# Second layer norm of a decoder block: application on ScalarE instead of VectorE, and three batches' moments with it

## The edit

`normalise2` moves from VectorE to ScalarE for all eight batches, as `scale * x + bias` with `bias = shift2 = -mean * rstd`, which one added VectorE operation forms for four batches at the end of `newton`. The moments of batches 5, 6 and 7 move from `bn_stats` and `bn_aggr` on VectorE to ScalarE: a pass with an accumulated sum, a pass of squares around the mean with an accumulated sum, and three operations on one column. `rsqrt2(1)` and `newton(1)` stand one tile later.

```diff
+        def normalise2(b):                                   # in the block of ScalarE
+            act.wait_ge(rs2_ok, b // HALF + 1)
...
+            act.activation(h2[:, b % 2, :], xs[:, b, :], ACT.Identity, scale=rs2[:, b:b + 1],
+                           bias=shift2[:, b:b + 1]).then_inc(h2_ok, 1)
+
+        def mean2(b):
+            j = 5 * (b - (B - 3))
+            act.wait_ge(x1_ok, N - B + b + 1)
+            act.activation(spare[:, :], xs[:, b, :], ACT.Identity, accum_out=total2[:, 0:1]).then_inc(moments_end, 1)
+            act.wait_ge(moments_end, j + 1)
+            act.activation(mv2[:, b, 0:1], total2[:, :], ACT.Copy, scale=1.0 / HID).then_inc(moments_end, 1)
+            act.activation(back2[:, :], total2[:, :], ACT.Copy, scale=-1.0 / HID).then_inc(moments_end, 1)
+
+        def variance2(b):
+            j = 5 * (b - (B - 3))
+            act.wait_ge(moments_end, j + 3)
+            act.activation(spare[:, :], xs[:, b, :], ACT.Square, bias=back2[:, 0:1],
+                           accum_out=square2[:, 0:1]).then_inc(moments_end, 1)
+            act.wait_ge(moments_end, j + 4)
+            act.activation(mv2[:, b, 1:2], square2[:, :], ACT.Copy, scale=1.0 / HID).then_inc(moments_end, 1)
...
+        normalise2(0)                                        # order of ScalarE
         copy_qrT(N - 1)
         copy_query(0)
         exp_s(N - 1)
         copy_o(N - 2)
         widen(N - 2)
+        normalise2(1)
         xexp(0)
...
         copy_vT(0)
+        normalise2(2)
         copy_xt(0, 1)
         xexp(3)
+        mean2(B - 3)
         copy_xt(0, 2)
         xexp(4)
+        variance2(B - 3)
         copy_query(2)
+        mean2(B - 2)
+        variance2(B - 2)
         copy_xt(0, 3)
         xexp(5)
-        rsqrt2(1)
+        mean2(B - 1)
+        variance2(B - 1)
+        normalise2(3)
         copy_vT(1)
         copy_mix(0)
         copy_xt(1, 0)
         xexp(6)
+        rsqrt2(1)
...
             if s < END:
                 copy_query(s + 1)
+            if s + 2 < B:
+                normalise2(s + 2)
...
+            dve.scalar_tensor_tensor(out=shift2[:, of], in0=mv2[:, of, 0], scalar=-1.0, in1=rs2[:, of], op0=ALU.mult,
+                                     op1=ALU.mult).then_inc(rs2_ok, 1)      # end of newton(g), VectorE
...
-        normalise2(0)                                        # order of VectorE
         decay_q(N - 1)
         join(N - 2)
         softmax_s(N - 1)
-        normalise2(1)
...
-        moments(B - 3)
         xsum(1)
         residual(N - 2)
-        normalise2(2)
         xmax(3)
         xsum(2)
-        moments(B - 2)
         xmax(4)
         xsum(3)
         residual(N - 1)
-        moments(B - 1)
-        variance(1)
         xmax(5)
         xsum(4)
-        normalise2(3)
         xmax(6)
         xsum(5)
-        newton(1)
+        variance(1)
         xmax(7)
         xsum(6)
+        newton(1)
...
-            if s + 2 < B:
-                normalise2(s + 2)
```

More of the change, by code:

```diff
@@ L218, in program @@
     rs2 = sb("rs2", [P, B])
+    shift2 = sb("shift2", [P, B])
+    total2 = sb("total2", [P, 1])
+    back2 = sb("back2", [P, 1])
+    square2 = sb("square2", [P, 1])
     st3 = sb("st3", [P, 6])
@@ L262, in program @@
     kbd = at("kbd", [P, 2, XP, XK], WOH)
+    spare = at("spare", [P, HID], WOH + 2 * KB)
     vbd = at("vbd", [P, XG, XK], WOH + 4 * KB)
@@ L398, in program @@
     moments2 = sem("moments2")
+    moments_end = sem("moments_end")
     ve2_ok = sem("ve2_ok")
@@ L1151, in rsqrt2 @@
             act.activation(y2[:, of], ln2[:, of], ACT.Exp, scale=-0.5).then_inc(y2_ok, 1)
+        def normalise2(b):
+            act.wait_ge(rs2_ok, b // HALF + 1)
+            if b == 0:
+                act.wait_ge(q_ps, N)
+            if b >= 2:
+                act.wait_ge(qx_ps, b - 1)
+            act.activation(h2[:, b % 2, :], xs[:, b, :], ACT.Identity, scale=rs2[:, b:b + 1],
[14 more added lines that the diff above has]
+            act.activation(mv2[:, b, 1:2], square2[:, :], ACT.Copy, scale=1.0 / HID).then_inc(moments_end, 1)
         def copy_query(b):
@@ L1576, in variance @@
             of = slice(g * HALF, (g + 1) * HALF)
-            dve.wait_ge(moments2, 2 * (HALF * g + HALF))
+            if g == 0:
+                dve.wait_ge(moments2, 2 * HALF)
+            else:
+                dve.wait_ge(moments2, 2 * (B - 3))
+                dve.wait_ge(moments_end, 15)
             dve.tensor_scalar(ve2[:, of], mv2[:, of, 1], EPS, None, ALU.add).then_inc(ve2_ok, 1)
@@ L1583, in newton @@
             dve.tensor_tensor(nt2[:, of], y2[:, of], y2[:, of], ALU.mult).then_inc(newton2, 1)
-            dve.wait_ge(newton2, 3 * g + 1)
+            dve.wait_ge(newton2, 4 * g + 1)
             dve.tensor_tensor(nt2[:, of], nt2[:, of], ve2[:, of], ALU.mult).then_inc(newton2, 1)
-            dve.wait_ge(newton2, 3 * g + 2)
+            dve.wait_ge(newton2, 4 * g + 2)
             dve.tensor_scalar(nt2[:, of], nt2[:, of], -0.5, 1.5, ALU.mult, ALU.add).then_inc(newton2, 1)
[L1588 to L1598, removed]
+            dve.wait_ge(newton2, 4 * g + 3)
+            dve.tensor_tensor(rs2[:, of], y2[:, of], nt2[:, of], ALU.mult).then_inc(newton2, 1)
+            dve.wait_ge(newton2, 4 * g + 4)
+            dve.scalar_tensor_tensor(out=shift2[:, of], in0=mv2[:, of, 0], scalar=-1.0, in1=rs2[:, of], op0=ALU.mult,
+                                     op1=ALU.mult).then_inc(rs2_ok, 1)
         def context_bias():
```

## What the kernel has to compute

```python
def _layernorm(x, axis=-1, eps=1e-05):
    m = jnp.mean(x, axis=axis, keepdims=True)
    v = jnp.var(x, axis=axis, keepdims=True)
    return (x - m) / jnp.sqrt(v + eps)
...
    x = x + _L0_attn_ref(_layernorm(x, axis=-1), L0_attn_Wq, ...)       # 32 heads, linear and sliding-window attention
    x = x + _L0_xattn_ref(_layernorm(x, axis=-1), ctx_4096, ctx_4096, ...)  # 16 heads of 8, 32 projected keys
    x = x + _L0_ffn_ref(_layernorm(x, axis=-1), L0_ffn_A_w, ...)        # 64 gated experts of rank 8, top 16
```

## The kernel as it stood

| | |
|---|---|
| time, median of 3 runs | 862.43 us (860.49 to 862.96) |
| the profiled execution: own time, span | 860.61 us, 858.7 us |
| TensorE matmuls busy | 828.0 us (96%) |
| VectorE busy | 654.8 us (76%) |
| ScalarE busy | 521.3 us (61%) |
| GpSimd busy | 561.1 us (65%) |
| mean granted TensorE clock | 0.996 |

### Its profile

One profiled execution on the slowest core, in us unless ns is written; L12 is line 12 of the kernel. 1 busy time (PEld: TensorE's weight loads), 2 busy tenths in 40 slices (PEclk: granted clock), 3 DMA queues, 4 the chain that ended last, 5 costly groups with the idle time before them and its releaser, 6 DMA issues. The chain is left out here.

```text
span 858.7 us, 15560 instructions
## 1 busy us (share of the span) xinstructions
PE 828.0 (96%) x5032; PEld 683.5 (80%) x5032; DVE 654.8 (76%) x1284; ACT 521.3 (61%) x1376; POOL 561.1 (65%) x563
## 2 busy tenths in 40 slices
PE   6899999999999999999999999999999998899998
PEld 5888888888888888888888888888887874356666
DVE  7777777778777877787778777867777889888874
ACT  4656575657565656565656565656566544777672
POOL 4748676768585858586767676767677662655551
PEclk9999999999999999999999999999999999999999
DMA  9320011001100110011001100110001000000001
GB/s 285 108 87 26 26 37 37 26 25 38 39 26 25 38 38 26 26 37 38 25 25 39 37 26 25 40 36 25 27 25 38 14 0 1 1 1 14 25 15 48
DMA packets 26928, 31.69 MB, mean 37 GB/s; under 512 B 2640, under 2 KB 15440, under 8 KB 26848
## 3 DMA queue, kind: packets, MB, share of 16 engines
q1 hardware_dynamic: 26848, 30.69, 11.8%
HBM read 28.59 MB, written 2.10 MB: 36 GB/s over the span
## 5 line engine op out<-in xcount | busy, mean ns | idle before, releaser
L1896 POOL TENSOR_TENSOR qr<-qs,cst 128x512 f32<-128x512 f32 x64 | 83.1, 1299 | 144.3 <-ACT qs L1111 144.3
L1111 ACT ACTIVATE qs<-bank 128x512 f32<-128x512 f32 x64 | 38.3, 599 | 119.1 <-PE bank L604 119.1
L602 PE MATMUL bank<-wq_hi,hT_hi 128*128 128x512 f32 x256 | 109.7, 429 | 0.0
L1119 ACT ACTIVATE eq<-qs,qmx 128x128 f32<-128x128 f32 x256 | 99.8, 399 | 14.1 <-DVE qmx L1510 14.1
L671 PE MATMUL bank<-wo_hi,oF 128*128 128x512 f32 x256 | 104.0, 406 | 0.0
L604 PE MATMUL bank<-wq_hi,hT_lo 128*128 128x512 f32 x256 | 100.8, 394 | 0.0
L672 PE MATMUL bank<-wo_lo,oF 128*128 128x512 f32 x256 | 100.6, 393 | 0.0
L603 PE MATMUL bank<-wq_lo,hT_hi 128*128 128x512 f32 x256 | 99.9, 390 | 0.0
L1510 DVE TENSOR_REDUCE qmx<-qs 128x4 f32<-128x512 f32 x64 | 43.8, 684 | 72.6 <-ACT qs L1111 72.5
L1889 POOL TENSOR_TENSOR qswap<-qs,cst 128x256 f32<-128x256 f32 x128 | 91.7, 738 | 0.0
L563 PE MATMUL bank<-wkv_hi,hT_hi 128*128 128x256 f32 x256 | 86.7, 338 | 2.1 <-DVE hT_lo L1460 1.1
(11 more groups left out here) (232 smaller groups left out, 2325.0 us busy)
## 6 DMA issues: line engine op xcount, KB each, us to landing
raw<-in_Wq SPq DMA_DIRECT2D x32, 256.0 KB, 2.8
raw<-in_Wo SPq DMA_DIRECT2D x32, 256.0 KB, 2.7
xs<-in_x SPq DMA_DIRECT2D x8, 256.0 KB, 5.9
raw<-in_Wk SPq DMA_DIRECT2D x16, 128.0 KB, 2.4
raw<-in_Wv SPq DMA_DIRECT2D x16, 128.0 KB, 2.7
ctx_sb<-in_ctxT SPq DMA_DIRECT2D x4, 512.0 KB, 8.3
out_x<-fin SPq DMA_DIRECT2D x7, 256.0 KB, 2.0
raw<-in_AT SPq DMA_DIRECT2D x4, 256.0 KB, 2.6
```

Source lines behind the costliest of these rows:

```text
L602: pe.matmul(Qp[:, :], hi[c], wq_hi[k % 2][:, c, :], start=(c == 0), stop=False)
L1119: op = act.activation(eq[:, g, :], qs[:, g, :], ACT.Exp, bias=qmx[:, g:g + 1], accum_out=qsm[:, g:g + 1])
L1896: pool.tensor_tensor(qr[:, :, :], qs[:, :, :], table(K_COS, GRP), ALU.mult).then_inc(qrope_a, 1)
```

## Timing with the edit

Change in run time: +0.24%.

| | before | after |
|---|---|---|
| median of 12 runs | 862.49 us | 864.11 us |
| range | 860.15 to 864.58 us | 862.02 to 864.83 us |
| ratio, 95% interval | | 1.0024 [1.0013, 1.0035] |
| profiled execution: time, span | 860.61, 858.7 us | 864.55, 862.7 us |

The kernel became slower by 0.24%, which is 2.1 us of 862.5, with 1.1 to 3.0 us as the interval; the two medians are 1.6 us apart. So the profiles show the mechanisms, and the ratio shows the size.

What follows compares the result with a forecast made beforehand. VectorE was taken as the bound from 700 to 740 us; 4.2 us leaving it against 8.3 us arriving on ScalarE, the new bound, netted 0, give or take a microsecond: 862.4 us, range 859.0 to 865.2.

Steps and rivals of the forecast that it cites:

- the rest is eaten by ScalarE, which hands over at about the time it did: Before the loop: beyond VectorE's 0.7 us gain, ScalarE's added work cancels the saving; sum 0, give or take a microsecond.
- 20.4 us of work: End of first stage, start of cross attention: 8.3 us added to ScalarE's 12.07 busy us in a 20 us stretch.
- the 4.2 us: Work leaving VectorE before 740 us: four normalisations of 0.54 us and three statistics passes of 0.68 us.
- The head start of 0.7 us: Start of cross attention: VectorE gains perhaps 0.7 us with the first two normalisations, and keeps it.
- The strongest way to the other side: ScalarE has more slack between its waits, so some 3 us come off: 859.4 us; faster by over 0.3% had chance 0.25.
- The prices: On ScalarE: normalisation about 0.82 us, each full pass about 0.63, accumulator read 0.19, tiny operations 0.2 each.
- ScalarE as the bound: Around the start of cross attention, ScalarE becomes the bound of the 20 us stretch, with 20.4 us of work.
- The loop's normalisations returning nothing when moved: In the loop, TensorE is busy 19.41 of 20 us, so the four normalisations there return about nothing.
- a normalisation in step two pushes the router's chain by 0.8 us: In step two, one more normalisation on ScalarE delays the router's chain by up to 0.8 us.

## Looking back

### Why the prediction was wrong

The forecast was no change, 862.4 us in 859.0 to 865.2, with 0.5 on "within 0.3%". The time, 864.11 us, lies in the range and the change within 0.3%, but beyond its uncertainty: the kernel is slower by 0.24% [0.13, 0.35].

**Main cause.** The moments of the last three batches, put on a ScalarE that carries the normalisations too, with the newton steps (small VectorE operations that need these moments) one tile later, make the hand-over to the loop late, that is, the start of tile 8 in step two, the first step of the loop. With only the eight normalisations moved the kernel took 861.49 us, 0.9991 of the time before; with the moments moved too 864.11 us, 1.0024: 0.33%, 2.8 us. In the trace the chain of waits runs on ScalarE for 10 us without a gap, 4.7 us of it moments, and tile 8 starts 1.8 us late. This part is shown. It needs both moves: with only the moments moved, newton steps late as well, the kernel took 862.58 us, 1.0009 [0.9999, 1.0020], and why both together cost more than the sum of each alone stays open.

How the 2.8 us divide is less sure. Leaving the moments out of the whole change, on every engine, gave 0.20% (1.7 us, and 2.4 us between runs at one mean clock), which is ScalarE's work. Putting the newton steps back to their earlier place in that kernel gave 0.14% (1.2 us, but only 0.4 us at one mean clock), with overlapping intervals, so in the time of the kernel this part is not shown. In the traces it is seen. VectorE waited 3.3 us for TensorE and ScalarE between 726 and 736 us, and then did the newton steps, 1.6 us, with TensorE idle for 2.3 us behind it; before, they stood a tile earlier. In all four profiles with late newton steps and the gap left open TensorE waited 2.1 to 2.3 us before the scores of tile 9 and then ran at half clock, and tile 10 came 6.8 us after tile 8, against 5.4 to 5.8 us in the three with early ones.

**The step that failed** was "the rest is eaten by ScalarE, which hands over at about the time it did". It weighed 20.4 us of work against a stretch of 20 and took the two as equal. Such a sum does not tell when the work is done: it stands in a list between exponentials and evictions that start only when TensorE or VectorE release them. ScalarE was busy 17.61 of 20 us, below the sum, and was late all the same. What the runs showed in its place is a hand-over 1.8 us late. Nothing was charged for `newton(1)` either, which the diff shows moving by one tile.

**Where VectorE was taken as the bound, wrong in size.** From VectorE's 19.24 busy us of 20 the prediction took it that most of the 4.2 us would come off the end if nothing else took their place. With the moments on no engine, the normalisations on ScalarE and the newton steps early, the kernel took 0.9990 of the time before [0.9978, 1.0003], about 0.9 us; with the moments back on VectorE, 2.6 us more work for it, 0.9991. So that work was worth little there; up to 0.6 us may be hidden, since the copies that stood in for the moments made VectorE wait before tile 5. In the whole change VectorE waited 1.15 us for the scores of tile 5, which stand in TensorE's list behind an output projection, and as long without any moments: behind the busy engine lay a second limit, nearly as near. The Trainium skill, in "Perfetto Trace Analysis", section Optimizing Scalar/DVE Operations, says that with VectorE saturated, moving some work to ScalarE may make sense. Here, with VectorE at 96% of the stretch, the normalisations moved alone gave 0.9991, not clear of zero, and the moments on top turned it to 1.0024.

**The head start of 0.7 us**, which VectorE was to gain with the first two normalisations, did not come in the profiled execution: tile 0, the first of the cross attention, started 0.6 us later, not earlier. TensorE stood at half clock for part of the stretch there (granted 0.66 from 705 to 710 us), and so it did in five of the six profiles with the normalisations on ScalarE (0.66 to 0.77) and in neither of the two with them on VectorE. Whether the change causes this is not shown: TensorE's wait in front of it was 1.73 us with the whole change and 1.54 before. In the sixth, with full clock there, tile 0 started at 710.30 us, 0.67 us early, but that execution was 0.43 us ahead already at 691 us, before anything had changed. That leaves 0.24 us for the normalisations, a third of what was forecast, on one profile.

**The strongest way to the other side**, that slack on ScalarE lets some 3 us come off, to 859.4 us, did not occur.

**What was right.** The prices: the normalisation 0.81 us (0.82), the passes 0.62 and 0.72 us (0.63), the small operations and the accumulator read 0.19 to 0.20 us. ScalarE as the bound: shown for 10 of the 20 us, where the chain runs on it. The loop's normalisations returning nothing when moved: with them back on VectorE the kernel took 1.0031 of the time before, no better than 1.0024. That a normalisation in step two pushes the router's chain by 0.8 us is not borne out by that run: tile 10 came 6.8 us after tile 8 with it and without it. That the time stayed within the forecast range is partly luck: of the gain of up to 4.2 us at VectorE no more than 0.9 us was seen, of the some 3.5 us eaten at ScalarE 1.7 to 2.8 us, and the two errors went opposite ways.

**Not settled:** how many of the 2.1 us are half clock falling more often on the path. Filling TensorE's idle time in step two with needless matmuls gave 1.0017 against 1.0024, which is inside the uncertainty; between runs at one mean clock it was 0.7 us. Moving the newton steps late with the moments on VectorE was not tried, and would weigh that part by itself.

### What to carry to other kernels

An engine that is busy 96% of a stretch is not proof that lighter work on it shortens the stretch; ask what its next wait would be once it is lighter, and find out by leaving the work out before finding it another home. When work moves to another engine, cost it by its place in that engine's list: what stands behind it and who waits for that, not by busy sums. And look at what must move along, such as the few small operations that depend on the result; they may land in a block on which another engine hangs.

### What the runs showed of the hardware

On VectorE a batch's moments took 0.9 us (0.68 and 0.18 us, two operations); on ScalarE 2.1 us, in five operations and two accumulator reads, of which the two full passes are only 1.3 us.

TensorE's granted clock fell to 0.50 after idle times of 1.2 to 2.3 us in a stretch with gaps, and came back about 3.4 to 7 us later; the transposes of a tile then took 1.09 instead of 0.66 us. Idle times of the same length also passed without a fall, as 1.54 us at 704 to 706 us in the kernel before. Where it fell differed between kernels that have the same order of work there: from 730 to 735 us the granted clock was 1.00 with the whole change and 0.66 with only the loop's normalisations put back. Between executions of the kernel before, a mean clock of 0.998 or 0.990 went with 860.4 or 863.5 us, 3 us apart, more than the change itself. The Trainium skill, in "TensorE: Matmul & The Clock Gate", section What's actually happening, says that the gate sets the clock by how busy the array has recently been, and knows a half and a full rate. The traces agree: the scores of a tile took 0.70 or 1.23 us, the transposes about 0.66 or about 1.1 us, apart from groups within which the clock changed, and the slow stretch of the whole change at 743 us came behind waits of 2.30 and 1.41 us.
